# A gated cross-attention and FP4 feed-forward block: the norms' statistics on VectorE, and a new order of the parts

### What does this kernel compute?

```python
Q = layernorm(x) @ W_q.T + b_q                 # 16 heads of 16
K = ctx @ W_k.T + b_k;  V = ctx @ W_v.T + b_v
attn = softmax(Q K^T / 4) V @ W_o.T + b_o      # within a sequence
x = x + tanh(g_xattn) * attn
h = layernorm(x)
# fp4_linear: both operands quantised to the grid 0, .5, 1, 1.5, 2, 3, 4, 6
# (and signs), with scale max|block|/6 for each block of 16
gate = fp4_linear(h, w_gate); up = fp4_linear(h, w_up)      # 704 wide
x = x + tanh(g_ffn) * fp4_linear(silu(gate) * up, w_down)
# layernorm: (x - mean) / sqrt(var + 1e-5)
```

### Which lines change?

The statistics are made by VectorE: `bn_stats` of each sequence's 256 columns and `bn_aggr` of its result, for the first norm (`statistics_x`, `aggregate`) and for the second (`statistics_x1`). ScalarE's two sums and two sums of squares of each norm (eight accumulating activations for each group) are gone. GpSimd's part of a norm is one piece of four small operations instead of two pieces of one and three. The parts of all engines and the transfer issues of SyncE are put in another order, some with another distance (keys 2 for 1, scores 3 for 2, and others), and RING is written anew to match. The arithmetic of the other parts is the same.

```diff
         x_in = sb("x_in", [P, 2, BATCHES, D])
         c_in = sb("c_in", [P, 2, BATCHES, D])
-        sum1 = sb("sum1", [P, BATCHES])
-        squares1 = sb("squares1", [P, BATCHES])
+        stats = sb("stats", [P, BATCHES, 6])
+        mv = sb("mv", [P, BATCHES, 2])
         var_e = sb("var_e", [P, BATCHES])
         rstd = sb("rstd", [P, BATCHES])
         neg = sb("neg", [P, BATCHES])
         shift = sb("shift", [P, BATCHES])
-        sum2 = sb("sum2", [P, BATCHES])
-        squares2 = sb("squares2", [P, BATCHES])
+        stats2 = sb("stats2", [P, BATCHES, 6])
+        mv2 = sb("mv2", [P, BATCHES, 2])
         var_e2 = sb("var_e2", [P, BATCHES])
         rstd2 = sb("rstd2", [P, BATCHES])
         neg2 = sb("neg2", [P, BATCHES])
...
-        RING = [(1, xnT_lo, 1, 1),
+        RING = [(8, hqT_lo, 4, 1),
+                (5, attn_ready, 2, 1),
+                (8, hqT_lo, 4, 2),
+                (2, kf_ready, 4, 4),
+                (5, attn_ready, 2, 2),
+                (6, xqT_lo, 1, 1),
+                (2, v_ready, 1, 1),
+                (5, aT_lo, 1, 1),
+                (6, gu_read, 4, 1),
+                (8, hqT_lo, 4, 4),
+                (6, gu_act, 8, 2),
+                (5, x1_ready, 1, 1),
+                (6, gu_read, 4, 2),
+                (1, xnT_lo, 1, 1),
                 (6, gu_read, 4, 3),
                 (6, gu_act, 8, 6),
                 (1, cT_lo, 1, 1),
-                (6, gu_read, 4, 4),
+                (8, o_ready, 1, 1),
                 (1, qf_ready, 4, 4),
-                (8, o_ready, 1, 1),
-                (7, hqT_lo, 4, 1),
-                (7, hqT_lo, 4, 2),
-                (4, attn_ready, 2, 1),
-                (1, kf_ready, 4, 4),
-                (4, attn_ready, 2, 2),
-                (5, xqT_lo, 1, 1),
-                (1, v_ready, 1, 1),
-                (7, hqT_lo, 4, 4),
-                (4, aT_lo, 1, 1),
-                (5, gu_read, 4, 1),
-                (5, gu_act, 8, 2),
-                (4, x1_ready, 1, 1),
-                (5, gu_read, 4, 2)]
-        XNT, GU3, GU4, CT, GU5, QP, DN, HT0, HT1, OT0, KP, OT1, XQT, VP, HT2, AT, GU0, GU1, OP, GU2 = range(20)
+                (6, gu_read, 4, 4)]
+        HT0, OT0, HT1, KP, OT1, XQT, VP, AT, GU0, HT2, GU1, OP, GU2, XNT, GU3, GU4, CT, DN, QP, GU5 = range(20)
...
             for it in range(ITERS):
+                if (g := group(it, 2)) is not None:
+                    send_k(g, 0)
+                if (g := group(it, 2)) is not None:
+                    send_k(g, 1)
+                if (g := group(it, 2)) is not None:
+                    send_k(g, 2)
+                if (g := group(it, 2)) is not None:
+                    send_q(g, 0)
+                if (g := group(it, 2)) is not None:
+                    send_q(g, 1)
                 if (g := group(it, 0)) is not None:
                     load_x(g)
-                if (g := group(it, 2)) is not None:
-                    send_k(g, 0)
                 if (g := group(it, 0)) is not None:
                     load_c(g)
                 if (g := group(it, 2)) is not None:
-                    send_k(g, 1)
-                if (g := group(it, 2)) is not None:
-                    send_q(g, 1)
-                if (g := group(it, 2)) is not None:
                     send_q(g, 2)
                 if (g := group(it, 2)) is not None:
-                    send_k(g, 2)
-                if (g := group(it, 2)) is not None:
                     load_ops(g)
-                if (g := group(it, 1)) is not None:
-                    send_q(g, 0)
                 if (g := group(it, 8)) is not None:
...
-            def minus_mean(g, sums, minus, summed, steps):
-                pool.wait_ge(summed, 4 * g + 2)
-                nc.gpsimd.tensor_scalar(minus[:], sums[:], -1.0 / D, None, ALU.mult).then_inc(steps, 1)
-
-            def scale_of_squares(g, squares, var, minus, rs, sh, summed, steps, applied):
-
-                pool.wait_ge(summed, 4 * g + 4)
-                nc.gpsimd.tensor_scalar(var[:], squares[:], 1.0 / D, LN_EPS, ALU.mult, ALU.add).then_inc(steps, 1)
+            pool.wait_ge(ident0, 5)
+
+            def scale_and_shift(g, aggregated, steps, mean_var, var, minus, rs, sh, applied):
+
+                pool.wait_ge(aggregated, 4 * g + 4)
+                nc.gpsimd.tensor_scalar(var[:], mean_var[:, :, 1], LN_EPS, None, ALU.add).then_inc(steps, 1)
+                nc.gpsimd.tensor_tensor(minus[:], mean_var[:, :, 0], minus_one[:], ALU.mult).then_inc(steps, 1)
                 wait_from(pool, applied, 2 * g)
                 pool.wait_ge(steps, 4 * g + 2)
                 nc.gpsimd.tensor_tensor(rs[:], var[:], minus_half[:], ALU.pow).then_inc(steps, 1)
...
-            def sums(g, x, scrap, total, summed, steps, transposed):
-
-                wait_from(act, steps, 4 * (g - 1) + 1)
-                wait_from(act, transposed, g)
-                for b in range(BATCHES):
-                    nc.scalar.activation(scrap[:, b], x[:, b], ACT.Identity, accum_out=total[:, b:b + 1]).then_inc(summed, 1)
-
-            def squares(g, x, scrap, total, minus, summed, steps):
-
-                act.wait_ge(steps, 4 * g + 1)
-                for b in range(BATCHES):
-                    nc.scalar.activation(scrap[:, b], x[:, b], ACT.Square, bias=minus[:, b:b + 1], accum_out=total[:, b:b + 1])\
-                        .then_inc(summed, 1)
-
...
+            def statistics(src, st, steps, g):
+                wait_from(dve, steps, 4 * g)
+                for b in range(BATCHES):
+                    dve.bn_stats(st[:, b], src[:, b]).then_inc(steps, 1)
+
+            def aggregate(st, mean_var, steps, scaled, g):
+                dve.wait_ge(steps, 4 * g + 2)
+                wait_from(dve, scaled, 4 * g)
+                for b in range(BATCHES):
+                    dve.bn_aggr(mean_var[:, b], st[:, b]).then_inc(steps, 1)
+
...
+            def statistics_x(g):
+                dve.wait_ge(x_loaded[g % 2], 16 * (g // 2) + 16)
+                statistics(x_in[:, g % 2], stats, ln1, g)
+
...
+            def statistics_x1(g):
+                dve.wait_ge(x1_ready, g + 1)
+                statistics(x1[:, g % X1_BUFS], stats2, ln2, g)
+                aggregate(stats2, mv2, ln2, ln2_scale, g)
+
```

More of the change, by code:

```diff
@@ L70, in flamingo_block @@
         minus_half = sb("minus_half", [P, 2])
+        minus_one = sb("minus_one", [P, 2])
         bq_t = sb("bq_t", [P, KD])
@@ L482, in _ @@
             for it in range(ITERS):
+                if (g := group(it, 2)) is not None:
+                    split_2(qf, qparts, q_split, g)
+                if (g := group(it, 5)) is not None:
+                    scale_and_shift(g, ln2, ln2_scale, mv2, var_e2, neg2, rstd2, shift2, xn2_ready)
+                if (g := group(it, 3)) is not None:
+                    split_max(g, 0)
+                if (g := group(it, 5)) is not None:
+                    block_scale(qx, xq_steps, g)
                 if (g := group(it, 6)) is not None:
                     product_C(g, 0)
[L485 to L488, removed]
                 if (g := group(it, 6)) is not None:
                     product_A(g, 1)
+                if (g := group(it, 0)) is not None:
+                    scale_and_shift(g, ln1, ln1_scale, mv, var_e, neg, rstd, shift, xn_ready)
                 if (g := group(it, 6)) is not None:
                     product_C(g, 1)
+                if (g := group(it, 1)) is not None:
+                    split_1(qf, qparts, q_split, g, qf_ready)
                 if (g := group(it, 3)) is not None:
                     split_max(g, 1)
[L495 to L498, removed]
+                if (g := group(it, 6)) is not None:
+                    block_scale(qh, hq_steps, g)
                 if (g := group(it, 1)) is not None:
@@ L624, in _ @@
             for it in range(ITERS):
-                if (g := group(it, 4)) is not None:
-                    exponential(g, 3)
+                if (g := group(it, 8)) is not None:
+                    hidden_high(g, 0)
+                if (g := group(it, 5)) is not None:
+                    exponential(g, 7)
+                if (g := group(it, 8)) is not None:
+                    hidden_high(g, 1)
+                if (g := group(it, 5)) is not None:
+                    take_oT(g, 1)
+                if (g := group(it, 4)) is not None:
+                    exponential(g, 0)
+                if (g := group(it, 2)) is not None:
+                    project(KP, kf, kparts, bk_t, 1.0, k_ps, k_split, k_out, kf_ready, g)
+                if (g := group(it, 6)) is not None:
+                    high(xqT[0][:], XQT, xqT_ps, g + 1, gu_ps, 6 * g, xqT_hi)
+                if (g := group(it, 4)) is not None:
+                    exponential(g, 1)
+                if (g := group(it, 2)) is not None:
+                    second_part(qf, qparts, q_split, g)
+                if (g := group(it, 2)) is not None:
+                    take_v(g)
+                if (g := group(it, 2)) is not None:
```

(176 more changed lines are left out.)

118 lines of the change are left out of this document (2 added, 116 removed).

### Where does the old version spend its time?

The page is one execution under the profiler, slowest core; times in us unless marked ns, Lnnn a source line. Parts: engine busy times, 40 slices in busy tenths (PEclk is TensorE's granted clock), DMA queues, the critical chain, the costliest instruction groups (busy, mean ns, idle before and its releaser), DMA issues.

```text
span 2019.3 us, 50508 instructions
## 1 busy us (share of the span) xinstructions
PE 1888.7 (94%) x18232; PEld 1632.6 (81%) x18232; DVE 1787.1 (89%) x2606; ACT 1470.7 (73%) x3861; POOL 1179.9 (58%) x1740
## 2 busy tenths in 40 slices
PE   1568999999999999999999999999999999999996
PEld 1457888888888888888888888888888888888876
DVE  6236999999999999999999999999999999999997
ACT  1567877777877777777778777777777787777652
POOL 2235665666566666656666666666566656666551
PEclk6788999999999999999999999999999999999998
DMA  2465555455545555554555455545555554555300
GB/s 87 102 126 117 116 121 121 119 116 118 126 112 121 119 123 115 119 125 116 117 119 126 109 124 119 126 112 118 125 118 115 119 126 112 123 117 115 80 23 22
DMA packets 206471, 226.33 MB, mean 112 GB/s; under 512 B 27280, under 2 KB 193680, under 8 KB 193936
## 3 DMA queue, kind: packets, MB, share of 16 engines
q1 hardware_dynamic: 199696, 221.53, 48.2%
q10 hardware_dynamic: 6528, 1.57, 0.4%
HBM read 154.34 MB, written 67.11 MB: 110 GB/s over the span
## 4 chain that ended last, share of the span: by engine, by line
PE 71%; DVE 22%; DMA 2%; ACT 2%; issue 2%; SPq 1%; POOL 0%; ACTq 0%; DVEq 0%; POOLq 0%
PE ring L892 49%; PE ring L914 6%; PE s_bank L989 4%; PE st_bank L959 4%; DVE hqT L736 4%; PE pv_bank L977 4%; DVE qx_c L726 3%; DVE x L806 2%; DVE xn L732 2%; DVE xn L719 2%; PE ring L1009 2%; PE ring L932 1%; DVE qx_v L722 1%; DMA qs<-mT 1%; DVE qx_v L728 1%
## 5 line engine op out<-in xcount | busy, mean ns | idle before, releaser
L892 PE MATMUL ring<-wguT,xqT 128*128 128x512 f32 (+1 forms) x2304 | 581.2, 388 | 0.7 <-DVE xqT L736 0.7
L892 PEld LDWEIGHTS ring<-wguT,xqT 128*128 128x128 f32 x2304 | 401.3, 190 | 48.3 <-DVE xqT L736 1.9
L616 ACT ACTIVATE pr<-st_bank 128x512 f32<-128x512 f32 x512 | 307.1, 600 | 149.0 <-PE st_bank L959 147.2
L783 DVE TENSOR_REDUCE mneg<-s_bank 128x8 f32<-128x1024 f32 x256 | 310.1, 1211 | 53.0 <-PE s_bank L989 53.0
L429 POOL TENSOR_SCALAR neg<-sum 128x2 f32<-128x2 f32 x128 | 114.8, 897 | 255.1 <-ACT xn L564 250.5
L892 PE MATMUL ring<-wdT,hqT 128*128 128x256 f32 x1920 | 252.2, 284 | 0.0
L892 PEld LDWEIGHTS ring<-wdT,hqT 128*128 128x128 f32 x1920 | 240.2, 190 | 0.0
L959 PE MATMUL st_bank<-qs,ks 99*128 99x128 bf16 x2048 | 204.1, 222 | 17.5 <-DMA qs<-mT 12.2
L467 POOL TENSOR_TENSOR h<-u,yh 128x512 f32<-128x512 f32 x128 | 170.8, 1335 | 46.0 <-issue 41.9
L959 PEld LDWEIGHTS st_bank<-qs,ks 99*128 99x128 bf16 x2048 | 124.9, 99 | 78.0 <-issue 52.9
L989 PE MATMUL s_bank<-ks,qs 96*128 96x128 bf16 x2048 | 159.4, 221 | 10.3 <-DMA ks<-k_scr 8.5
(11 more groups left out here) (135 smaller groups left out, 4759.3 us busy)
## 6 DMA issues: line engine op xcount, KB each, us to landing
ks<-k_scr SPq DMA_DIRECT2D x384, 128.0 KB, 6.8
q_scr<-qparts SPq DMA_DIRECT2D x384, 64.0 KB
k_scr<-kparts SPq DMA_DIRECT2D x384, 64.0 KB
qs<-q_scr SPq DMA_DIRECT2D x64, 384.0 KB, 4.7
x_in<-in_x_dram SPq DMA_DIRECT2D x64, 256.0 KB, 3.0
c_in<-in_ctx_dram SPq DMA_DIRECT2D x64, 256.0 KB, 2.9
qs<-q_scr SPq DMA_DIRECT2D x64, 256.0 KB, 5.3
x<-in_x_dram SPq DMA_DIRECT2D x64, 256.0 KB, 2.7
```

The costliest lines, as they stand in the source:

```text
L616: nc.scalar.activation(pr[:, n % PR_BUFS], st_bank[:].rearrange("p (h t) -> p h t", h=4), ACT.Exp).then_inc(p_ready, 1)
L783: dve.tensor_reduce(mneg[:, b, 8 * (i % 2):8 * (i % 2) + 8], s_bank[:].rearrange("p j (h t) -> p (j h) t", t=SEQ), AX.X, ALU.max, negate=T ...
L892: ins = pe.matmul(dst, lhs[a][k], rhs[b][k], start=(first and k == 0 and i == 0), stop=(k == n - 1 and i == 2))
```

### What were the times without the change?

| what | value |
| --- | --- |
| median of 3 runs | 2022.59 us (2019.90 to 2023.55) |
| the profiled execution's own time | 2021.09 us |
| its span, first to last instruction | 2019.3 us |
| mean granted clock | 0.973 of full speed |
| TensorE (PE) busy | 1888.7 us, 94% |
| VectorE (DVE) busy | 1787.1 us, 89% |
| ScalarE (ACT) busy | 1470.7 us, 73% |
| GpSimd (POOL) busy | 1179.9 us, 58% |
| share of the chain that ended last | PE 71%, DVE 22%, DMA 2%, ACT 2%, issue 2% |

### Faster or slower?

New time over old: 1.0044, so close to no change.

The kernel took 2032.72 us (median of 5 runs, 2029.58 to 2035.63) where the kernel before took 2023.55 us in the same comparison: a ratio of 1.0044 with a 95% interval of 1.0025 to 1.0063, slower by about 9 us.

A forecast was written before the change was run, and what follows sets the result against it. The prediction took TensorE, busy 297.1 of 300 us, to bound the steady part. From 2022 us, 3 to 10 us more waiting, with filling and draining shifting a few microseconds either way, gave 2027 us, range 2008 to 2050.

The forecast's parts named there:

- The new work on VectorE: Steady part, VectorE: four bn_stats and four bn_aggr add 1.4 to 2.4 us an iteration, estimated 1.9.
- half of the 1.7 us lost beside GpSimd: Steady part, VectorE: some 1.7 us an iteration lost to GpSimd is open to a better order; half assumed saved.
- forecast at 28.2 us: Steady part: VectorE's need per iteration if the new order saves half the GpSimd loss, against about 29 us an iteration.
- TensorE stays the bound: Steady part: TensorE still sets the time, with somewhat more waiting, 0.05 to 0.15 us an iteration, 3 to 10 us in all.
- filling and draining shift by a few microseconds either way: Both ends of the pipeline: their time changes by a few microseconds, in either direction.
- The strongest way to the other side: Steady part: new order avoids nearly all GpSimd collisions and closes TensorE's last gaps, 2012 us; faster by over 0.2%: chance 0.34.

### Why was the prediction right in its time and wrong in its place?

**What costs the 9 us.** The main cause is the new order's longer filling and draining of the pipeline, taken together: up to the residual of group 10 (VectorE's addition of the attention to x) and from that of group 60 to the last result, before took 554.8 us and after 566.0, +11.2 us, while the steady part between gave -1.6; the two profiled spans differ by 9.7. By this instruction 9.0 of the 11.2 us lie in the draining, 123.6 us before and 132.6 after; by others it is less, 5.0 us by VectorE's work on the transposed context and 1.6 by the first row maximum of a group, which the new order itself moved; the sum of both ends is 9 to 11 us by each. The statistics are not behind it: with the old order and only the statistics on VectorE both ends took 554.8 us, and the draining 124.8; in all five kernels of the new order the draining took 131.2 to 132.6.

**The new work on VectorE, estimated at 1.9 us an iteration, was sized rightly.** The eight instructions (four `bn_stats`, four `bn_aggr`) took 0.79 + 0.66 + 0.32 = 1.8 us of VectorE's time from start to start. Put alone into the old order, they made the kernel take 2044.3 us, ratio 1.0110 (1.0082 to 1.0138): the period went from 29.22 to 29.69 us.

**That the new order would save half of the 1.7 us lost beside GpSimd held almost to the number.** VectorE's operations that met a GpSimd operation lost 1.82 us an iteration before and 0.99 after. The half was a supposition without a reason, so that it came true is luck. VectorE was forecast at 28.2 us and measured at 28.43.

**The step that failed was that TensorE stays the bound and waits 0.05 to 0.15 us more an iteration, 3 to 10 us in all.** The period did not grow: 29.22 and 29.19 us. TensorE's busy time read as 99% hid that it could be shorter; it fell from 28.9 to 28.2 us an iteration with the same matmuls, and was 28.7 again with the row maxima made earlier. Where it fell no run takes apart; the ends of matmuls are modelled in a profile, so that short waits may hide in busy time. What it gained went into a 1.0 us wait for a 6 us transfer of row maxima. That transfer was no longer in the way when the transposition ahead of it was made earlier, and yet the period stayed at 29.16 us, since VectorE, 28.69 us busy, was right behind. Narrowing the statistics to 16 of 256 columns, a probe that computes something else, alone left it at 29.19. Both together gave 28.55 us and a kernel of 1991.6 us (ratio 0.9833, 0.9799 to 0.9866). The new order thus has two limits of one length, near the old period. Nothing in the runs ties them to it.

**That filling and draining shift by a few microseconds either way was the term mis-sized.** They gave +11 us, all of the loss. That the kernel came out slower, and within 6 us of the 2027 predicted, is luck: the 3 to 10 us stood in the term that gave nothing, and the loss in the term put at nothing.

**What in the draining costs.** With the division of the second heads moved ahead of the block maxima of h, TensorE's clock was full in the last two intervals between residuals (0.94 and 0.93 in after), and these took 1.3 us less together; they were still 3.8 us longer than before's. The rest goes with two readings that no run takes apart: the new order leaves more work for the end (661 matmuls instead of 627 in the three intervals between the last four residuals), and VectorE stands idle for 7.2 us there instead of 3.1; 3.4 us of it are waits for ScalarE and 2.0 for TensorE. How the loss divides between these stays open.

**The strongest way to the other side** was that the order also closes TensorE's gaps, for 2012 us. It did not happen, and no kernel with the whole work reached it: a single transposition put earlier took the kernel to 2023.2 us, and only with 1 us of VectorE's statistics left out as well was it 1991.6.

### What carries over to other kernels?

In a software pipeline a share of 99% busy says that an engine shows hardly a gap, not that its work is at its shortest (28.9 us an iteration in one order, 28.2 in another); compare the period with the engine's busy time an iteration in another order. Where two loops have nearly the same length, removing one shows nothing: take away both before a cause is dropped. Judge a new order in three parts, filling, period and draining, since an order can hold the period and still lose at the ends; and follow more than one instruction, since the border between the parts moves with it.

### What did the runs show of the hardware?

One swap of neighbouring parts on VectorE, with no change of work, changed its busy time by 0.8 us an iteration and the span from 2029.0 to 2071.0 us, 0.79 of the 0.8 us at two operations, the scaling of h (1.96 us for 1.63) and a mask (1.24 for 0.78), which in the rows shown begin while a GpSimd operation with two inputs runs. The same 1408-column mask took 0.51, 0.78, 1.12, 1.16 and 1.24 us on the mean in five kernels.

The work saved by narrower statistics, 1.0 us an iteration, was mostly lost again in this way: VectorE's busy time fell by only 0.3 us. A saving on VectorE next to a busy GpSimd is not worth its own length until the neighbours' new places are known.

TensorE's clock fell to its lower level (1.2 of 2.4 GHz) in after's draining behind idle stretches of 1.2 and 0.5 us with 0.5 us of work between them, as at 1940 us, while in before two stretches of 1.2 and 1.3 us with 0.6 us of work between, at 1954 us, were followed by full clock. The length of the gaps alone did not decide it.
